# Zero fills on ScalarE, outer products at the landing of the context, values in the second norm's wait, routing behind the first two gelus

## The edit

- The zero fills of both halves of `kz`, of `vo` and of 32 rows of `qs` become ScalarE copies of a zero column (`clear`): `kz` before its first square root, `vo` and `qs` behind the first four `weights_high`. The square root's and the gelu's tables are called up by small activations of their own (`table`). GpSimd writes the ones of `vo` behind its mask work.
- The loads of x and D are issued by ScalarE, the context moves ahead of the second Toeplitz chunk. GpSimd's outer products wait for `d_in_ok` (the product of the normed x and the context).
- TensorE's first run of idle matmuls (`keep_warm`) reads a tile of zeros, has 14 in place of 8 pairs, and waits for one VectorE memset only. `convolve(4)` and `convolve(5)` move about the sums, `sum_rows(1)` stands behind the key projection.
- The value projection stands ahead of the first turn, with its bias as one matmul of 512 columns.
- VectorE takes the two batches of the second norm interleaved, with the split of the first batch before the apply of the second. ScalarE takes both roots before both copies.
- The copy of the logits on ScalarE stands behind `vo`; the four picks of the router (compare and multiply) become one compare ahead of the first two hidden products and one multiply.

```diff
             sp.dma_start(ctx_t[:, :, :], a["ctx_t"]).then_inc(ctx_t_in, DMA)
-            sp.dma_start(x_all[:, :, :], a["x"].rearrange("b p l -> p b l")).then_inc(x_in, DMA)
...
             toeplitz_load(0)
-            sp.dma_start(dcol[:, :], bass.AP(a["D"].tensor, 0, [[0, P], [1, H]])).then_inc(d_in, DMA)
+            sp.dma_start(ctx[:, :].rearrange("p (b l) -> p b l", b=B), a["ctx"].rearrange("b p l -> p b l")).then_inc(ctx_in, DMA)
             toeplitz_load(1)
-            sp.dma_start(ctx[:, :].rearrange("p (b l) -> p b l", b=B), a["ctx"].rearrange("b p l -> p b l")).then_inc(ctx_in, DMA)
             toeplitz_load(2)
...
             nc.gpsimd.tensor_copy(identb[:, :], ident[:, :]).then_inc(identb_ok, 1)
-            for n in range(2):
-                nc.gpsimd.tensor_copy(identb_twice[:, P * n:P * n + P], ident[:, :]).then_inc(identb_ok, 1)
-            nc.gpsimd.memset(sum_cols[:, :], 0.0).then_inc(sum_clear, 1)
             nc.gpsimd.memset(one_row[:, :], 1.0).then_inc(const_ok, 1)
...
-            nc.gpsimd.memset(vo[:, :, :, :].rearrange("p b k v -> p (b k v)"), 0.0).then_inc(vo_clear, 1)
-            pool.wait_ge(vo_clear, 1)
-            for r in range(4):
-                at = VB * r + HD * (r ^ 1)
-                ones = vo[:, :, :, :].rearrange("p b k v -> p (b k) v")[:, :, at:at + P].rearrange("p n (q c) -> p n q c", c=32)
-                nc.gpsimd.memset(ones[:, :, :, 0:HD], 1.0).then_inc(vo_clear, 1)
-            pool.wait_ge(vo_clear, 5)
-            nc.gpsimd.memset(qs[MAX_AT:P].rearrange("p a l -> p (a l)").bitcast(U32), 0).then_inc(cleared, 1)
-            pool.wait_ge(cleared, 1)
             pool.wait_ge(ctx_t_in, DMA)
-            pool.wait_ge(xn_ok, 2)
+            pool.wait_ge(d_in_ok, 1)
             for k in range(KB):
...
             assert steps[0] == AUG_STEPS
+            pool.wait_ge(vo_clear, 1)
+            for r in range(4):
+                at = VB * r + HD * (r ^ 1)
+                ones = vo[:, :, :, :].rearrange("p b k v -> p (b k) v")[:, :, at:at + P].rearrange("p n (q c) -> p n q c", c=32)
+                nc.gpsimd.memset(ones[:, :, :, 0:HD], 1.0).then_inc(vo_clear, 1)
...
-            act.wait_ge(eps_ok, 1)
+            act.dma_start(x_all[:, :, :], a["x"].rearrange("b p l -> p b l")).then_inc(x_in, DMA)
+            act.dma_start(dcol[:, :], bass.AP(a["D"].tensor, 0, [[0, P], [1, H]])).then_inc(d_in, DMA)
+            act.wait_ge(eps_ok, 2)
+            nc.scalar.activation(table[:, :], epsc[:, :], ACT.Sqrt, bias=epsc[:, :]).then_inc(table_ok, 1)
+            def clear(tile, done):
+                nc.scalar.copy(tile, zero[0:tile.shape[0], 0:1].broadcast_to(tile.shape)).then_inc(done, 1)
+            for e in range(2):
+                clear(kz[:, e].rearrange("p a l -> p (a l)").bitcast(F32), kz_clear)
             for b in range(B):
                 norm_root(act, 0, b)
-            for m in range(CONV_PAIRS):
+            def keep_spread(m):
                 act.wait_ge(spread, m + 1)
                 nc.scalar.copy(work[:, 2 * m:2 * m + 2, :], bank[:, SPREAD_BANK + m % HALF_PAIRS, :].rearrange("p (e l) -> p e l", e=2)).then_inc(spread_ok, 1)
-            for j in range(3):
+            for m in range(CONV_PAIRS):
+                keep_spread(m)
+            for j in range(WS):
                 weights_high(j)
+            clear(vo[:, :, :, :].rearrange("p b k v -> p (b k v)"), vo_clear)
+            clear(qs[MAX_AT:P].rearrange("p a l -> p (a l)").bitcast(F32), cleared)
+            act.wait_ge(small_in, 3 * DMA)
+            nc.scalar.copy(wa_high[:, :, :], wa[:, :, :]).then_inc(wa_ok, 1)
             act.wait_ge(kv_in, 4 * DMA)
+            nc.scalar.mul(wqkv[:, 0, :], wqkv[:, 0, :], SCALE).then_inc(wq_scaled, 1)
+            nc.scalar.mul(bqk[:, 0:1], bqk[:, 0:1], SCALE).then_inc(wq_scaled, 1)
             act.wait_ge(kv_done, 1)
...
-            act.wait_ge(small_in, 3 * DMA)
-            nc.scalar.copy(wa_high[:, :, :], wa[:, :, :]).then_inc(wa_ok, 1)
-            nc.scalar.mul(wqkv[:, 0, :], wqkv[:, 0, :], SCALE).then_inc(wq_scaled, 1)
-            nc.scalar.mul(bqk[:, 0:1], bqk[:, 0:1], SCALE).then_inc(wq_scaled, 1)
             for b in range(B):
                 norm_root(act, 1, b)
+            for b in range(B):
                 act.wait_ge(x_turned, b + 1)
                 nc.scalar.copy(x_high[:, :, P * b:P * b + P], turned_at(6, b)).then_inc(x_high_ok, 1)
-            act.wait_ge(logged, 1)
-            nc.scalar.copy(lgt[:, :], bank[0:E, 4, 0:T]).then_inc(lgt_ok, 1)
-            for j in range(3, WS):
-                weights_high(j)
             act.wait_ge(kv_done, 1 + B * KB)
...
                 nc.scalar.activation(dst, src, ACT.Identity, scale=mask_col[:, n % KB, n // KB:n // KB + 1]).then_inc(vo_ok, 1)
+            act.wait_ge(logged, 1)
+            nc.scalar.copy(lgt[:, :], bank[0:E, 4, 0:T]).then_inc(lgt_ok, 1)
+            act.wait_ge(table_ok, 1)
+            nc.scalar.activation(table[:, :], epsc[:, :], ACT.Gelu).then_inc(table_ok, 1)
...
         def _(dve):
+            nc.vector.memset(warm[:, :], 0.0).then_inc(warm_ok, 1)
             nc.vector.memset(epsc[:, :], EPS).then_inc(eps_ok, 1)
-            nc.vector.memset(kz[:, 0].rearrange("p a l -> p (a l)").bitcast(U32), 0).then_inc(kz_clear, 1)
+            nc.vector.memset(zero[:, :], 0.0).then_inc(eps_ok, 1)
+            nc.vector.memset(sum_cols[:, :], 0.0).then_inc(sum_clear, 1)
             dve.wait_ge(ident_ok, 1)
...
             nc.vector.tensor_copy(pick_row[:, :, :], in_tile[:, :].rearrange("p (c o) -> p c o", o=1).broadcast_to([P, 32, HD])).then_inc(row_ok, 1)
-            nc.vector.memset(kz[:, 1].rearrange("p a l -> p (a l)").bitcast(U32), 0).then_inc(kz_clear, 1)
...
                 norm_mean(dve, 0, b)
+            dve.wait_ge(d_in, DMA)
+            dve.wait_ge(head_ok, 1)
+            nc.vector.tensor_tensor(head_d[:, :], head_of[:, :], dcol[:, :], ALU.mult).then_inc(head_ok, 1)
+            dve.wait_ge(head_ok, 2)
+            nc.vector.tensor_copy(spread_d[:, :, :], head_d[:, :].rearrange("p (h o) -> p h o", o=1).broadcast_to([P, H, HD])).then_inc(head_ok, 1)
             for b in range(B):
                 norm_apply(dve, 0, b)
+            dve.wait_ge(ctx_in, DMA)
+            dve.wait_ge(xn_ok, 2)
+            nc.vector.tensor_tensor(rest[:, 0, :], xn[:, :, :].rearrange("p b l -> p (b l)"), ctx[:, :], ALU.mult).then_inc(d_in_ok, 1)
             def conv_scale(m):
...
-            dve.wait_ge(d_in, DMA)
-            dve.wait_ge(head_ok, 1)
-            nc.vector.tensor_tensor(head_d[:, :], head_of[:, :], dcol[:, :], ALU.mult).then_inc(head_ok, 1)
-            conv_scale(0)
-            dve.wait_ge(head_ok, 2)
-            nc.vector.tensor_copy(spread_d[:, :, :], head_d[:, :].rearrange("p (h o) -> p h o", o=1).broadcast_to([P, H, HD])).then_inc(head_ok, 1)
-            conv_scale(1)
-            dve.wait_ge(ctx_in, DMA)
-            dve.wait_ge(xn_ok, 2)
-            nc.vector.tensor_tensor(rest[:, 0, :], xn[:, :, :].rearrange("p b l -> p (b l)"), ctx[:, :], ALU.mult).then_inc(d_in_ok, 1)
-            for m in range(2, 5):
+            for m in range(4):
                 conv_scale(m)
...
             nc.vector.memset(cw[:, :, CT + E:CT + NE], 1.0).then_inc(cw_clear, 1)
+            conv_scale(4)
+            conv_scale(5)
             dve.wait_ge(d_spread, 1)
             nc.vector.tensor_tensor(rest[:, 1, :], bank[:, D_BANK, :], ctx[:, :], ALU.mult).then_inc(d_ok, 1)
-            conv_scale(5)
+            conv_scale(6)
             dve.wait_ge(d_ok, 1)
...
             nc.vector.tensor_tensor(x_flat, x_flat, rest[:, 1, :], ALU.add).then_inc(d_added, 1)
-            for m in range(6, CONV_PAIRS):
-                conv_scale(m)
+            conv_scale(7)
+            dve.wait_ge(wa_ok, 1)
+            nc.vector.tensor_tensor(wa_low[:, :, :], wa[:, :, :], wa_high[:, :, :].bitcast(F32), ALU.subtract).then_inc(wa_ok, 1)
+            def conv_add(b):
+                nc.vector.tensor_tensor(x_all[:, b, :], bank[:, 6 + b, 0:L], x_all[:, b, :], ALU.add).then_inc(conv_added, 1)
+            def split_first(b):
+                dve.wait_ge(x_high_ok, b + 1)
+                nc.vector.tensor_tensor(x_low[:, :, P * b:P * b + P], turned_at(6, b), x_high[:, :, P * b:P * b + P].bitcast(F32), ALU.subtract).then_inc(x_low_ok, 1)
...
             dve.wait_ge(d_added, 1)
-            for b in range(B):
-                nc.vector.tensor_tensor(x_all[:, b, :], bank[:, 6 + b, 0:L], x_all[:, b, :], ALU.add).then_inc(conv_added, 1)
-                dve.wait_ge(conv_added, b + 1)
-                norm_stats(1, b)
-                norm_mean(dve, 1, b)
-            for b in range(B):
-                norm_apply(dve, 1, b)
-            dve.wait_ge(wa_ok, 1)
-            nc.vector.tensor_tensor(wa_low[:, :, :], wa[:, :, :], wa_high[:, :, :].bitcast(F32), ALU.subtract).then_inc(wa_ok, 1)
-            for b in range(B):
-                dve.wait_ge(x_high_ok, b + 1)
```

(66 more changed lines are left out.)

## What the kernel has to compute

```python
x = x + _L0_xattn_ref(ctx, ctx, _layernorm(x), ssm_kernel, D, 8)   # gated long convolution
x = x + _L0_ffn_ref(_layernorm(x), wa, rg, ..., sb2)               # 16 experts, top 2, and 2 shared
x = x + _L1_xattn_ref(_layernorm(x), ctx, mask, mask, Wq, ...)     # masked attention, 16 heads of 8
x = x + _L1_ffn_ref(_layernorm(x), W_fc, W_proj)                   # ternary weights, relu squared, rms norm

# _L0_xattn_ref, with k_ = v_ = ctx and q_ = layernorm(x), by head h and column l
kv = jnp.einsum('bhil,bhjl->bijhl', k_, v_)
y = jnp.fft.irfft(rfft(kv, 2 * L) * rfft(ssm_kernel, 2 * L))[..., :L]
out = jnp.einsum('bijhl,bhil->bjhl', y + kv * D, q_)
# _L0_ffn_ref
aff = jax.nn.sigmoid(jnp.einsum('bsd,de->bse', x, wa))
topk_p, topk_i = jax.lax.top_k(aff, 2)
topk_p = topk_p / jnp.sum(topk_p, axis=-1, keepdims=True)
combine = jnp.sum(one_hot(topk_i, E) * topk_p[..., None], axis=2)
# each expert: w2(gelu(x g + gb) * (x w1 + b1)) + b2; routed ones weighed by combine
```

## The kernel as it stood

| what | before |
|---|---|
| time, median of 3 runs (lowest to highest) | 168.59 us (167.49 to 168.96) |
| the profiled execution's own time; its span on core 0, the slowest | 168.47 us; 166.8 us |
| busy: PE, PEld, DVE, ACT, POOL | 137.8, 99.6, 113.7, 87.6, 76.4 us |
| mean granted clock, cores 0 to 7 | 0.918 to 0.938 |
| chain that ended last: PE, DVE, issue, ACT, DMA | 49%, 20%, 14%, 12%, 2% |
| Toeplitz chunk, 512 KB: median from issue to landing | 8.2 us |
| context, 256 KB: median from issue to landing | 8.2 us |

### Profiler output for the unedited kernel

How to read it: one execution, slowest core, us unless ns; L and a number is a source line. 1 busy time by engine, 2 the same in 40 slices (tenths; PEclk the granted TensorE clock), 3 DMA queues, 4 the chain that set the end, 5 groups by cost and what they waited for, 6 DMA issues and landing times.

```text
span 166.8 us, 3744 instructions; the slowest of 8 cores (164.5 to 166.8 us)
## 1 busy us (share of the span) xinstructions
PE 137.8 (83%) x1020; PEld 99.6 (60%) x1020; DVE 113.7 (68%) x228; ACT 87.6 (52%) x180; POOL 76.4 (46%) x124
## 2 busy tenths in 40 slices
PE   3559797496999999999995619999799998699862
PEld 2247476164898889899884506554334333578751
DVE  6963926521247445899999785687777898775972
ACT  0032460310677459975520303546988899766850
POOL 7906888400457648899820890042223430100630
PEclk9969999955589999999999985899999999999999
DMA  5899961970106336667131000000000000000001
GB/s 135 160 373 346 212 223 48 361 278 21 40 0 172 111 98 191 152 163 232 33 86 67 35 0 0 0 0 4 0 2 4 2 0 4 2 0 4 0 0 63
DMA packets 6776, 15.11 MB, mean 91 GB/s; under 512 B 1398, under 2 KB 3205, under 8 KB 6405
## 3 DMA queue, kind: packets, MB, share of 16 engines
q1 hardware_dynamic: 6757, 14.88, 30.0%
HBM read 14.21 MB, written 0.67 MB: 89 GB/s over the span
## 4 chain that ended last, share of the span: by engine, by line
PE 49%; DVE 20%; issue 14%; ACT 12%; DMA 2%; DVEq 1%; ACTq 0%
PE bank L1153 7%; PE bank L1259 5%; PE bank L1244 4%; PE bank L1191 4%; PE bank L1284 4%; PE bank L1069 4%; PE bank L1306 3%; PE bank L1067 2%; DVE x_all L851 2%; ACT work L698 2%; DVE xn L335 2%; PE bank L1117 2%; PE bank L1116 2%; DVE work L775 2%; DMA ctx_t<-in_ctx_t 2%
## 5 line engine op out<-in xcount | busy, mean ns | idle before, releaser
L505 POOL TENSOR_TENSOR w_low<-w_raw,w_high 128x512 fp32r<-128x512 f32 x18 | 23.4, 1308 | 20.8 <-ACT w_high L581 20.5
L961 DVE TENSOR_REDUCE mx<-bank 128x2 f32<-128x512 f32 x32 | 21.0, 688 | 6.9 <-PE bank L1259 6.4
L1153 PE MATMUL bank<-x_high,w_high 128*128 128x256 f32 x72 | 23.6, 328 | 0.6 <-DVE y L841 0.6
L1153 PE MATMUL bank<-x_low,w_high 128*128 128x256 f32 x72 | 20.9, 291 | 0.0
L1153 PE MATMUL bank<-x_high,w_low 128*128 128x256 f32 x72 | 20.9, 290 | 0.0
L1191 PE MATMUL bank<-w_raw,y 128*128 128x256 f32 x72 | 18.5, 381 | 1.8 <-DVE y L841 1.1
L698 ACT ACTIVATE work<-bank 128x512 f32<-128x512 f32 x32 | 17.3, 601 | 2.1 <-PE bank L1284 1.5
L1153 PEld LDWEIGHTS bank<-x_high,w_high 128*128 128x128 f32 x72 | 14.5, 201 | 2.3 <-issue 1.9
L1153 PEld LDWEIGHTS bank<-x_low,w_high 128*128 128x128 f32 x72 | 14.5, 201 | 0.3
L1191 PEld LDWEIGHTS bank<-w_raw,y 128*128 128x128 f32 x72 | 12.3, 188 | 3.8 <-issue 2.7
L1153 PEld LDWEIGHTS bank<-x_high,w_low 128*128 128x128 f32 x72 | 14.4, 200 | 0.0
(11 more groups left out here) (189 smaller groups left out, 322.9 us busy)
## 6 DMA issues: line engine op xcount, KB each, us to landing
w_raw<-in_experts SPq DMA_DIRECT2D x18, 384.0 KB, 3.7
front<-in_toeplitz SPq DMA_DIRECT2D x4, 512.0 KB, 8.2
front<-in_w_fc SPq DMA_DIRECT2D x1, 1024.0 KB, 4.7
front<-in_w_proj SPq DMA_DIRECT2D x1, 1024.0 KB, 7.1
pick_q<-in_pick_q SPq DMA_DIRECT2D x1, 576.0 KB, 8.2
att_k_dram<-kpart SPq DMA_DIRECT2D x3, 128.0 KB, 3.1
kz<-att_k_dram SPq DMA_DIRECT2D x2, 192.0 KB
ctx_t<-in_ctx_t SPq DMA_DIRECT2D x1, 256.0 KB, 2.6
```

The costliest lines, as they stand in the source:

```text
L505: nc.gpsimd.tensor_tensor(w_low[:, s, :], w_raw[:, j % WR, 0:WU], w_high[:, s, :].bitcast(F32), ALU.subtract).then_inc(w_low_ok, 1)
L961: nc.vector.tensor_reduce(mx[:, u, i % KB, :, i // KB], bank[:, g % 3, :].rearrange("p (e s) -> p e s", e=2), AX_X, ALU.max).then_inc(redu ...
L1153: mm = nc.tensor.matmul(o, w[:, j % WS, c], xs[:, k, :], start=(k == 0 and n == 0), stop=(k == KB - 1 and n == 2))
```

## A guess before measuring

The prediction took VectorE's chain to bound the front and second norm, and TensorE the experts, which simply move. Savings of 3 + 4.3 + 1.4 + 0.5 = 9.2 us led to 159.5 us, range 156.5 to 163.0.

## Measured

The edit saved 1.1% of the run time.

The changed kernel takes 166.40 us, the median of 12 runs (165.85 to 168.17), beside 168.51 us for the kernel before on the same chip: ratio 0.9891, 95% interval 0.9864 to 0.9917. The change gains 1.1%, about 2 us of the 9.2 forecast.

A forecast was written before the change was run, and what follows sets the result against it.

The forecast's parts named there:

- the second norm: After the convolution, gather to logits: values ahead of the first turn leave VectorE's serial chain, 11.3 to about 7 us, 4.3 saved.
- the front: Start of kernel: memsets off VectorE end the outer products near 7 us, first convolution near 8, norm earlier; 3 us saved.
- the picks: Router: four picks of 1.67 us become one multiply of about 0.2, comparison done earlier; 1.4 us saved.
- the clock's term: TensorE's half-rate stretches at clock 0.52 and 0.51: fewer idle gaps give 0.5 us back, no more.
- a small risk: ScalarE's fills of vo and qs delay the second root, which would give back only 1 or 2 us.
- The rival of the prediction: Half clock fallen in the gaps lasts 20 us into the experts, costing about 10 us: 169.5 us; chance of slower 0.03.

## Looking back

### Why the prediction was wrong

**The outcome in one sentence.** The kernel gained only 1.1% (168.51 to 166.40 us) because much of what its best part gained, the second norm with the values moved into its wait, was lost again to zero fills on ScalarE that held up the update of x: with that part alone on the kernel before the time was 165.48 us (ratio 0.9799, against 0.9891 for the whole change), and with the fills of `vo` and `qs` taken off ScalarE again, all else as changed, it was 164.88 us (0.9785).

By the median core the forecast of 9.2 us became 2.7: the front gave 1.25 in place of 3, the wait ahead of the update cost 2.2 in place of nothing, the second norm gave 2.7 in place of 4.3, the picks 0.35 in place of 1.4, and the stretch that holds the clock's term 0.6 in place of 0.5.

**The step that failed most: ScalarE's fills counted as nothing in the sum.** The prediction named them as a small risk that "would give back only 1 or 2 us", by delaying the root of the second norm. The price was about right (1.5 to 1.8 us), but it was no risk, it happened on every core, and the wait was another. What the prediction left out is the order. The fills (2.43 and 1.90 us) stand behind the third and fourth `w_high`, ScalarE's copies of the experts' weights in their high parts, which wait for these weights to land (until about 25.4 and 26.3 us on the slowest core). And they stand ahead of `wa_high`, the same small copy for the router, which VectorE now needs for `wa_low` before its first update of x. The update came 2.45 us behind the convolution's sums by the median core, where before it came 0.23 behind: 2.2 us lost. Some 0.8 us of it is `wa_low` itself, which took 1.0 us beside a busy GpSimd in place of 0.18. With the fills back on GpSimd the distance was 0.2 us again and the kernel 1.5 to 1.8 us faster, so this wait is shown to be a cause. It also hid what the front gained: thirty pairs of idle matmuls at the start in place of fourteen made the sums ready 0.7 us earlier and the time not shorter at all.

**The front: 3 us forecast, 1.25 measured.** VectorE was indeed freed, and the outer products started at 4.93 instead of 7.78 us by the median core. The first convolution was forecast near 8 and came at 9.99 (before: 10.34), as it then waited for the first Toeplitz chunk (3.9 us of TensorE's time on the slowest core, while on every core the products had ended at least 1.5 us before). The forecast took the 8.2 us that a chunk needs from its issue to its landing for a time on the clock of the kernel. The first chunk needed 8.2 us here too, by the median core (7.0 to 8.9), but it was issued at 1.52, so it was there near 9.7. In the kernel before it was there near 9.0 (issued at 1.99, median 7.05), hidden behind the products that ended at 10.2: little more than 1 us could be gained there before the chunk was the next to be waited for. Besides, TensorE's clock fell in this wait or soon after it on six of the eight cores: there 4.3 to 4.5 us passed from the first convolution to the spreading of the queries, on the other two 2.8. The order of the loads matters here: on the kernel with the fills on GpSimd, the Toeplitz chunk ahead of the transposed context moved the first convolution from 9.96 to 11.98 us and the time from 164.88 to 167.92 us.

**The second norm: the mechanism was right, the size too large.** 4.3 us were forecast, from 11.3 us on core 0 to 7. Seven was right (7.17 by the median core, 6.7 with this part alone). But from the update of x to the logits the median core of the kernel before took 9.86 us, not core 0's 11.2: the term is 2.7 us in the changed kernel and 3.2 with the part alone. The baseline was read from the core with the longest span, on which the values happened to run wholly at half clock (5.7 us between the turns; 3.9 to 4.7 on the other seven).

**The picks: 1.4 us forecast, about 0.35 measured.** Four multiplies of 1.67 us in total stood on the core's chain of before, and one of 0.2 was to replace them. It took 1.05 us. Of the four, too, the first alone took 1.06 us and the others 0.28 each. GpSimd's work at that time points to the reason (the kernel before on core 0, then VectorE and GpSimd of the changed kernel on core 1):

```profile
L878 DVE TENSOR_SCALAR pick<-countf,best_atf,prob x4: 282/284/1059, 50.4 to 51.8; 128x16 f32<-128x16 f32 x4
```

```profile
44.14 0.23 DVE L893 TENSOR_TENSOR pick<-countf,best_atf 128x64 f32<-128x64 f32 x1
48.55 1.05 DVE L904 TENSOR_TENSOR pick<-pick,prob 128x64 f32<-128x64 f32 x1 [0.17 <-DVE prob L901]
48.23 1.29 POOL L498 TENSOR_TENSOR w_low<-w_raw,w_high 128x512 fp32r<-128x512 f32 x1 [9.87 <-ACT w_high L574]
```

The compare of the same 64 columns took 0.23 us with GpSimd idle. The multiply started inside GpSimd's product of `w_low` and ended 0.08 us behind it, and so it did on all eight cores (0.07 to 0.09). No run took GpSimd's product away from it. So VectorE saved 0.55 us (2.03 to 1.48 from the scaled probabilities to the weights, on every core), not 1.4. From the turn of the router's weights to the first routed expert's output 2.01 us became 1.66 by the median core, and with the picks left as before, in the kernel with the second norm's part alone, it was 2.21. TensorE has no idle time left in this stretch (1.62 to 1.70 us on the eight cores, and on three cores of the kernel before already), and the two second products and one first product queued ahead of the turn take 3.1 us before and after, so a quicker multiply would have gained no more here. A row's place on a chain isn't what its removal is worth.

**The clock: 0.5 us forecast.** From the logits to the turn of the router's weights 0.6 us were gained; how much of it is the clock wasn't isolated. The rival of the prediction, a half clock lasting 20 us into the experts, did not come: from 47.5 to 53.0 us the slowest core's granted clock was 1.00 again.

**Slowest core against median core.** Loads decide more of the front now, and the cores' spans in one execution lie 4.1 us apart (median over the runs) in place of 2.3. Against the 12 runs of the kernel before that accompanied the first experiments, the median core gained 2.2 us (165.35 to 163.12), the slowest 1.9 (166.75 to 164.90). That took another 0.4 us of the gain, a small part of the miss.

**What stays open.** The front and the picks were never run without the second norm's part. With the fills off ScalarE the whole change (0.9729 to 0.9840) can't be told from the second norm's part alone (0.9743 to 0.9855), though the median core's span is about 1.5 us shorter (160.7 against 162.2 to 162.4 us). So in the time of the kernel no gain of the front and the picks is shown.

### What to carry to other kernels

Work moved to an idle engine costs its place in that engine's order, not its duration: list what stands ahead of it that waits for a load, and what stands behind it that another engine wants. Before a saving is counted, read what comes second at that place (here a Toeplitz chunk in flight behind the outer products, TensorE's queue behind the picks), on the median core as well as on the slowest. Add the time of its issue to a transfer's time to landing. Look at what GpSimd does while a short VectorE instruction runs: a long row can be a wait inside the instruction. A change of many parts can be worth less than its best part, so time that part alone.

### What the runs showed of the hardware

VectorE's short instructions were stretched to the end of GpSimd's. Beside GpSimd's products of `w_low` a multiply of 64 columns took 1.05 us where the compare of as many took 0.23 with GpSimd idle, a subtraction of 32 columns 1.00 us where it took 0.18, and a copy of 256 columns 2.51 us beside GpSimd's memset of `vo` where it took 0.28 without.

TensorE's clock at the front isn't told by the length of its idle stretch. In one execution (fills on GpSimd) core 3 waited 2.82 us for the Toeplitz chunk and its first convolutions ran at full clock; core 2 waited 3.73 us and they ran at half; but core 4 waited only 2.65 us and ran at half from its first product (timelines of TensorE on cores 3, 2 and 4):

```profile
9.19 0.46 PE L1093 MATMUL bank<-front 128*128 128x128 f32 x2 [2.82 <-DMA front<-in_toeplitz]
9.48 0.60 PE L1095 MATMUL bank<-front 128*128 128x256 f32 x2
```

```profile
10.71 0.77 PE L1093 MATMUL bank<-front 128*128 128x128 f32 x2 [3.73 <-DMA front<-in_toeplitz]
11.27 1.06 PE L1095 MATMUL bank<-front 128*128 128x256 f32 x2
```

```profile
9.61 0.77 PE L1093 MATMUL bank<-front 128*128 128x128 f32 x2 [2.65 <-DMA front<-in_toeplitz]
10.17 1.06 PE L1095 MATMUL bank<-front 128*128 128x256 f32 x2
```

The granted clock was 1.00 on core 3 from 9.2 to 12.0 us and 0.50 on core 2 from 10.7 to 15.5, so the two levels of 2.4 and 1.2 GHz; the pair of 256-column products takes 0.60 us at one and 1.06 at the other. In the changed kernel the clock fell on the two cores that waited least (1.94 and 1.97 us) and held on two that waited 3.12 and 3.50. With thirty pairs of idle matmuls, which left waits of at most 1.51 us, the first two convolutions ran at full clock on all 16 cores of two kernels. The Trainium skill, "TensorE: Matmul & The Clock Gate", section "What's actually happening", calls the lower level the default, which sustained activity releases; the start of the changed kernel agrees, where on core 1 the idle matmuls took 0.42 us each until 4.1 us and then 0.27.

The order of the first loads sets the front: 512 KB put ahead of the 256 KB of the transposed context moved the start of the outer products from 5.1 to 9.3 us by the median core.
